# The eighth pass of an attention loop, written out without the work for a ninth

### What does this kernel compute?

```python
def _phi(x, rf, m):
    norms_sq = jnp.sum(x * x, axis=-1, keepdims=True)
    proj = jnp.einsum('bhtd,md->bhtm', x, rf)
    scale = jnp.exp(-norms_sq * 0.5) / math.sqrt(m)
    return jnp.concatenate([jnp.cos(proj), jnp.sin(proj)], axis=-1) * scale
...
def heads(w):
    return (x @ w.T).reshape(B, T, H, Dh).transpose(0, 2, 1, 3)
Q, K, V = (heads(wq), heads(wk), heads(wv))
Qf = _phi(Q, rf, m)
Kf = _phi(K, rf, m)
KV = jnp.einsum('bhnd,bhnv->bhdv', Kf, V)
QKV = jnp.einsum('bhnd,bhdv->bhnv', Qf, KV)
K_sum = jnp.sum(Kf, axis=2)
Z = jnp.maximum(jnp.einsum('bhnd,bhd->bhn', Qf, K_sum)[..., None], 1e-06)
out = (QKV / Z).transpose(0, 2, 1, 3).reshape(B, T, D)
return out @ wo.T
```

### What was edited?

The loop of each compute engine runs seven passes (Fori from 0 to LAST = 7), and the eighth is written out with plans K_LAST and Q_LAST, which hold the `n 0`, `p 0` and `o` pieces alone. The tables that tell which semaphore frees a bank, and at which count, have a second version for that pass. The queue of SyncE loads weights in six passes and stores in eight; it waits for two fewer weight loads of each kind at the end.

```diff
@@ -622,6 +622,26 @@
                  ("p", 1, 0, 0, MM), ("p", 1, 1, 0, MM), ("p", 1, 2, 0, MM), ("n", 1),
                  ("p", 2, 0, 0, MM), ("p", 2, 1, 0, MM), ("p", 2, 2, 0, MM), ("v", 0), ("v", 1), ("v", 2)]
 
+        LAST = JP - 1
+
+        K_LAST = [[x for x in step if x[0] == "n" or x[:2] == ("p", 0)] for step in K_PLAN]
+        Q_LAST = [[x for x in step if x[0] == "o"] for step in Q_PLAN]
+
+        def is_last(j):
+            return isinstance(j, int) and j == LAST
+
+        def k_plan(j):
+            return K_LAST if is_last(j) else K_PLAN
+
+        def q_plan(j):
+            return Q_LAST if is_last(j) else Q_PLAN
+
+        def pairs(eng, body):
+
+            with eng.Fori(0, LAST) as j:
+                body(j)
+            body(LAST)
+
         def readers(pieces):
 
             found = []
@@ -638,31 +658,39 @@
 
         READ = readers(piece for step in K_PLAN + Q_PLAN for piece in step)
         NG = len(READ)
+        LAST_READ = readers(piece for step in K_LAST + Q_LAST for piece in step)
         START_READ = readers(START)
         NS = len(START_READ)
 
-        FREAD = [(s_r, NT + 12, 0)]
-        for t in range(NT + 2):
-            FREAD += [(s_r, NT + 12, t + 1)] if t + 1 < NT else []
-            FREAD += [(s_exp[x[1]], 1, 0) for x in K_PLAN[t] if x[0] == "n"]
-        for i in range(6):
-            FREAD += [(s_r, NT + 12, NT + 2 * i), (s_r, NT + 12, NT + 2 * i + 1)]
-            FREAD += [(s_exp[x[1]], 1, 0) for x in Q_PLAN[i] if x[0] == "n"]
+        def angle_readers(k_steps, q_steps):
+
+            found = [(s_r, NT + 12, 0)]
+            for t in range(NT + 2):
+                found += [(s_r, NT + 12, t + 1)] if t + 1 < NT else []
+                found += [(s_exp[x[1]], 1, 0) for x in k_steps[t] if x[0] == "n"]
+            for i in range(6):
+                found += [(s_r, NT + 12, NT + 2 * i), (s_r, NT + 12, NT + 2 * i + 1)]
+                found += [(s_exp[x[1]], 1, 0) for x in q_steps[i] if x[0] == "n"]
+            return found
+
+        FREAD = angle_readers(K_PLAN, Q_PLAN)
+        LAST_FREAD = angle_readers(K_LAST, Q_LAST)
         NU = NT + 12
         NE = len(FREAD)
         FS = 3
         assert NG % 3 == 0 and NS % 3 == 0 and NE % 3 == 0 and NU % 2 == 0
-        UNIT = [f for f in range(NE) if FREAD[f][0] is s_r]
-        NORM = {m: [f for f in range(NE) if FREAD[f][0] is s_exp[m]][0] for m in range(2)}
-
-        def use(piece):
+        UNITS = {last: [f for f in range(len(r)) if r[f][0] is s_r] for last, r in ((False, FREAD), (True, LAST_FREAD))}
+        NORMS = {last: {m: f for m in range(2) for f in range(len(r)) if r[f][0] is s_exp[m]}
+                 for last, r in ((False, FREAD), (True, LAST_FREAD))}
+
+        def use(piece, j=None):
 
             key = {"w": lambda: (s_wlo, (4, 0, 2)[piece[1]] + piece[2]),
                    "p": lambda: (s_vt, piece[2]) if piece[1] == 2 else (s_lo[piece[1]], piece[2]),
                    "v": lambda: (s_vs, piece[1]), "o": lambda: (s_ot, piece[1])}[piece[0]]()
             where = [[g for g, r in enumerate(table) if r[0] is key[0] and r[2] == key[1]]
-                     for table in (READ, START_READ)]
-            return where[0][0], (where[1][0] if where[1] else None)
+                     for table in (LAST_READ if is_last(j) else READ, START_READ)]
+            return (where[0][0] if where[0] else None), (where[1][0] if where[1] else None)
 
         def chunk(c):
             first, number = CH[c]
@@ -670,7 +698,7 @@
 
         def filled(eng, j, piece):
 
-            g, g0 = use(piece)
+            g, g0 = use(piece, j)
             eng.wait_ge(s_gen, g0 + 1 if j is None else j * NG + NS + g + 1)
             return gen[(g0 if j is None else g) % 3]
 
@@ -693,16 +721,23 @@
             sp.wait_ge(s_gen, 6)
             for m in (1, 2, 0):
                 sp.dma_start(w_raw[:, m, :], (wq, wk, wv)[m][P:2 * P, :]).then_inc(s_raw[m], 16)
-            with sp.Fori(0, JP) as j:
-                nxt = sp.snap((j + 2) % JP)
+            def load_weights(j):
                 for m in (1, 2, 0):
 
                     sp.wait_ge(s_gen, j * NG + NS + use(("w", m, 1))[0] + 1)
-                    sp.dma_start(w_raw[:, m, :], (wq, wk, wv)[m][bass.ds(nxt * P, P), :]).then_inc(s_raw[m], 16)
+                    sp.dma_start(w_raw[:, m, :], (wq, wk, wv)[m][bass.ds(j * P + 2 * P, P), :]).then_inc(s_raw[m], 16)
+
+            def store(j):
                 sp.wait_ge(s_ot, j * 3 + 6)
                 sp.dma_start(o_scr[bass.ds(j, 1), :, :].rearrange("a p n -> p (a n)"), ot[:, :]).then_inc(s_st, 16)
+
+            with sp.Fori(0, JP - 2) as j:
+                load_weights(j)
+                store(j)
+            for j in range(JP - 2, JP):
+                store(j)
             for m in range(3):
-                sp.wait_ge(s_raw[m], 16 * (JP + 2))
+                sp.wait_ge(s_raw[m], 16 * JP)
             sp.wait_ge(s_st, 16 * (JP + 1))
 
         @block.gpsimd
@@ -739,8 +774,8 @@
                 if kind == "n":
 
                     m = piece[1]
-                    act.wait_ge(s_fea, 2 if j is None else j * NE + FS + NORM[m] + 1)
-                    nc.scalar.activation(es[:, m, :, :], fea[1 if j is None else NORM[m] % 3][0:TR, 0:2 * NT].rearrange(
+                    act.wait_ge(s_fea, 2 if j is None else j * NE + FS + NORMS[is_last(j)][m] + 1)
+                    nc.scalar.activation(es[:, m, :, :], fea[1 if j is None else NORMS[is_last(j)][m] % 3][0:TR, 0:2 * NT].rearrange(
                         "p (t h) -> p t h", h=2), ACT.Exp, bias=c_ln[0:TR, 0:1], scale=-0.5).then_inc(s_exp[m], 1)
                 elif kind == "w":
                     m, b = piece[1:]
@@ -776,11 +811,12 @@
             for piece in START[6:]:
                 read(None, piece)
 
-            with act.Fori(0, JP) as j:
+            def pair(j):
                 def rounded(n, rows, size):
                     act.wait_ge(s_sc, j * NU + n + 1)
-                    act.wait_ge(s_fea, j * NE + FS + UNIT[n] + 1)
-                    nc.scalar.activation(ub[n % 2][0:rows, 0:size], fea[UNIT[n] % 3][0:rows, 0:size],
+                    f = UNITS[is_last(j)][n]
+                    act.wait_ge(s_fea, j * NE + FS + f + 1)
+                    nc.scalar.activation(ub[n % 2][0:rows, 0:size], fea[f % 3][0:rows, 0:size],
                                          ACT.Identity, bias=c_round[0:rows, 0:1]).then_inc(s_u, 1)
 
                 def sincos(n, rows, size, sin_out, cos_out):
@@ -797,7 +833,7 @@
                         if t - 1 >= 2:
                             act.wait_ge(s_kv, j * NT + t - 2)
                         sincos(t - 1, TR, 512, kf[k][:, 1, :], kf[k][:, 0, :])
-                    for piece in K_PLAN[t]:
+                    for piece in k_plan(j)[t]:
                         read(j, piece)
 
                 act.wait_ge(s_kl, j * NT + NT)
...
@@ -966,13 +1006,13 @@
                     pe.wait_ge(sem_, j * per + n + 1)
                     pe.wait_ge(s_vs, j * 3 + 3)
                 else:
-                    sem_, per, n = READ[g - 3]
+                    sem_, per, n = (LAST_READ if is_last(j) else READ)[g - 3]
 
                     pe.wait_ge(sem_, j * per + per + n + 1)
 
             def free_fea(j, f):
 
-                sem_, per, n = FREAD[(f - 3) % NE]
+                sem_, per, n = (LAST_FREAD if is_last(j) and f >= 3 else FREAD)[(f - 3) % NE]
                 pe.wait_ge(sem_, j * per + n + 1 + (per if f >= 3 else 0))
 
             PASSES = ((0, 0), (0, 1), (1, 0))
@@ -986,15 +1026,15 @@
                         bank = fea[1]
                         pe.wait_ge(s_sq[m], 3)
                     else:
-                        free_fea(j, NORM[m])
-                        bank = fea[NORM[m] % 3]
+                        free_fea(j, NORMS[is_last(j)][m])
+                        bank = fea[NORMS[is_last(j)][m] % 3]
                         pe.wait_ge(s_sq[m], j * 3 + 3 + (0, 3)[m])
                     for t in range(NT):
                         ins = nc.tensor.matmul(bank[0:TR, 2 * t:2 * t + 2], sq[:, t * TR:(t + 1) * TR], hsel[:, :],
                                                start=True, stop=True)
                     ins.then_inc(s_fea, 1)
                     return
-                g, g0 = use(piece)
+                g, g0 = use(piece, j)
                 bank = gen[(g0 if j is None else g) % 3]
                 if kind != "p" or piece[3] == 0:
                     free(j, g0 if j is None else g)
...
@@ -1111,7 +1152,7 @@
                         output(i // 2 - 1, i % 2)
                     if i < 6:
                         angles(i // 2, i % 2)
-                    for piece in Q_PLAN[i]:
+                    for piece in q_plan(j)[i]:
                         do(j, piece)
                     if i == 0:
 
@@ -1121,6 +1162,8 @@
                                 ins = nc.tensor.transpose(acc[h][:, f * DV:(f + 1) * DV], kvt[:, h, f * P:(f + 1) * P],
```

(15 more changed lines are left out.)

### What did one profiled run look like?

The page is one execution under the profiler, slowest core; times in us unless marked ns, Lnnn a source line. Parts: engine busy times, 40 slices in busy tenths (PEclk is TensorE's granted clock), DMA queues, the critical chain, the costliest instruction groups (busy, mean ns, idle before and its releaser), DMA issues. The chain is left out here.

```text
span 1750.9 us, 29843 instructions
## 1 busy us (share of the span) xinstructions
PE 1471.4 (84%) x9990; PEld 1205.4 (69%) x9991; DVE 1007.9 (58%) x2005; ACT 744.6 (43%) x1181; POOL 144.8 (8%) x250
## 2 busy tenths in 40 slices
PE   1887978759999999999999999999567972799994
PEld 1676766547887968788696877969545862666662
DVE  5776767545547384564737557373515658355553
ACT  2323232244556455555655556465300006345553
POOL 3343433300000000000000000000100000000000
PEclk9999999979999999999999999999877995899996
DMA  4212122250000000000000000000433434112221
GB/s 130 78 59 87 58 73 71 64 198 1 25 27 24 0 27 24 27 24 27 24 0 27 24 27 24 7 32 12 161 136 113 122 111 186 64 65 75 75 75 47
DMA packets 50915, 106.34 MB, mean 61 GB/s; under 512 B 15489, under 2 KB 29739, under 8 KB 50884
## 3 DMA queue, kind: packets, MB, share of 16 engines
q1 hardware_dynamic: 50884, 105.95, 18.5%
HBM read 73.85 MB, written 32.09 MB: 61 GB/s over the span
## 5 line engine op out<-in xcount | busy, mean ns | idle before, releaser
L1021 PE MATMUL a_psg<-a_x,a_wt 128*128 128x500 f32 (+1 forms) x1872 | 398.8, 364 | 14.0 <-DVE a_x L886 11.8
L1021 PEld LDWEIGHTS a_psg<-a_x,a_wt 128*128 128x128 f32 x1872 | 321.4, 195 | 72.5 <-issue 16.9
L897 DVE SCALAR_TENSOR_TENSOR a_r<-a_u,a_psf 125x512 f32<-125x512 f32 (+2 forms) x176 | 110.6, 628 | 183.8 <-ACT a_u L783 183.4
L379 DVE TENSOR_SCALAR n_ohs<-n_iotas,n_edget 125x1256 bf16<-125x1256 int16 x236 | 130.8, 554 | 66.6 <-issue 52.2
L783 ACT ACTIVATE a_u<-a_psf,a_cround 125x512 f32<-125x512 f32 (+2 forms) x176 | 112.9, 646 | 121.3 <-PE a_psf L1089 104.8
L1103 PEld LDWEIGHTS a_psa<-a_kv,a_qf 128*125 128x125 f32 x1280 | 145.3, 189 | 2.0
L1103 PE MATMUL a_psa<-a_kv,a_qf 128*125 128x65 f32 x1280 | 145.1, 271 | 0.0
L472 PE MATMUL n_psa<-n_ohd,n_ohs 125*128 125x75 bf16 x2320 | 108.4, 209 | 37.0 <-DVE n_ohd L382 33.6
L472 PEld LDWEIGHTS n_psa<-n_ohd,n_ohs 125*128 125x128 bf16 x2320 | 96.4, 105 | 43.9 <-DVE n_ohd L382 41.7
L1372 PE MATMUL o_pst<-o_wt,o_oh 128*125 128x512 f32 x480 | 118.0, 406 | 3.9 <-DVE o_oh L1291 3.9
L282 ACT ACTIVATE n_sums<-n_psa 125x375 f32<-125x375 f32 x100 | 43.0, 482 | 180.0 <-PE n_psa L478 176.8
(11 more groups left out here) (274 smaller groups left out, 2375.1 us busy)
## 6 DMA issues: line engine op xcount, KB each, us to landing
f_araw<-at_scr SPq DMA_DIRECT2D x12, 610.4 KB
at_scr<-n_at SPq DMA_DIRECT2D x50, 122.1 KB
n_xin<-in_x_dram SPq DMA_DIRECT2D x12, 500.0 KB
o_of<-o_scr SPq DMA_DIRECT2D x12, 500.0 KB, 11.7
o_x<-in_x_dram SPq DMA_DIRECT2D x12, 500.0 KB
f_xin<-x_scr SPq DMA_DIRECT2D x12, 500.0 KB
a_wraw<-in_L_mix_wk_dram SPq DMA_DIRECT2D x10, 512.0 KB, 3.6
a_wraw<-in_L_mix_wv_dram SPq DMA_DIRECT2D x10, 512.0 KB, 3.5
```

The costliest lines, as they stand in the source:

```text
L379: nc.vector.tensor_scalar(oh_s[par][:, h, :], iota_s[:, :], edge_t[:, 0, bass.ds(c, 1)], None, ALU.is_equal)
L897: nc.vector.scalar_tensor_tensor(out=r, in0=u, scalar=ROUND, in1=fea[UNIT[n] % 3][0:rows, 0:size], op0=ALU.subtract, op1=ALU.subtract).the ...
L1021: ins = nc.tensor.matmul(bank[:, 0:size], wt[:, m, pw, k, :], xa[:, px, k, o:o + size], start=(n == 0), stop=(n == MM - 1))
```

### What were the times without the change?

| | |
|---|---|
| time, median of 3 runs | 1753.68 us (1752.07 to 1754.65) |
| span of the profiled execution | 1750.9 us |
| PE busy | 1471.4 us, 84% |
| DVE busy | 1007.9 us, 58% |
| ACT busy | 744.6 us, 43% |
| weight loads in the loop (wk), first and last issue | 451.2 and 1175.8 us |
| last store of the attention stage issued | 1240.41 us |

### Did it help?

The edit hardly moved the run time (-0.37%).

The changed kernel took 1746.2 us, the median of 13 runs (1737.91 to 1750.03), where the kernel before took 1752.07 us in 13 runs (1749.33 to 1757.71). The ratio is 0.9963, with a 95% interval of 0.9952 to 0.9975: faster by 0.37%, about 6 us. The profiled execution spans 1745.8 us where the one before spanned 1750.9.

A forecast was written before the change was run, and what follows sets the result against it. TensorE bounds the last pass's second half; 33 us leave it, but exposed waits make it 42 us from 59.66. With 2 us of first half, 19.5 us less, minus 1 us for cold code: 1735.0 us (1730.5 to 1741.5).

The forecast's parts named there:

- What was removed: Second half of the eighth pass: unused key and value projections (28.5 us), norms (2.24), transposes (2.7) leave TensorE, 33 us.
- The first half: Eighth pass, first half: sixteen weight transposes (2.4 us), four ScalarE copies and four VectorE subtractions go, about 2 us sooner.
- Exposed chains: Eighth pass, second half: output products wait for sine and cosine, transposes for VectorE; about 42 us where it took 59.66.
- The clock: Eighth pass, second half: matmuls that stay keep their durations, measured at granted clock 0.99, about 30 us on TensorE.
- The way to the other side: Eighth pass: idle TensorE halves the clock for its last 40 us; 1753.7 - 19.5 + 20 + 3, 1757 us; slower 0.02.
- Straight code: Written-out eighth pass: code met cold takes 1 us off the gain.

### Why was the prediction wrong?

It forecast 1735.0 us (1730.5 to 1741.5), with a chance of 0.96 for faster. The kernel was faster, by 0.37%, but at 1746.2 us the gain was a third of the forecast. The main cause is TensorE's clock: the second half of the written-out pass ran at a granted clock of 0.60 instead of 0.99. With 41 matmuls added there that nobody reads, so that the half ran at 1.00, the pass is 22.0 us shorter than in the kernel before; as the changed kernel ran it, it is 6.3 us shorter. The forecast was 18.5.

**What was removed, right.** The two projections of a ninth pair, its norms, its value and weight transposes left TensorE's queue: 398 matmul records of the second half became 215.

**The first half, right.** The forecast was 2 us for the weight transposes and copies; it fell from 43.88 to 41.30 us, by 2.6. Part of that is luck of the clock, which dipped at the end of this half in the kernel before (0.78 in the window from 1178 us) and not in the changed one. With such a dip the same code took 42.35 to 42.51 us in three runs, so the removed work alone is worth between 1.4 and 2.6 us.

**Exposed chains, right in kind and close in size.** The forecast said that each output product would wait for sine and cosine, and each output transpose for the scaling, and put the second half at 42 us for it, instead of the 30 us of bare work. Three of the six products waited so, and all three transposes. With matmuls that nobody reads in those waits, so that the clock stayed at 1.00, the half took 40.19 us.

**The clock, the step that failed.** The sum took the durations of the kernel before for every matmul that stays, and thus full clock; the fall to half was named only as the way to the other side, at a chance of 0.02. At the granted clock of 0.60 the six output products took 31.0 us where they had taken 18.1 (three of 3.60, one of 3.61, two of 1.86). The last four sets of angles took 8.9 us for 5.1, the output transposes 2.8 for 1.6. Together that is 17.9 us; 15.8 us of it came back when the waits were filled (55.95 to 40.19 us). The rest cost next to nothing, because at full clock the chains leave more to wait for: the six places, open or filled, come to 12.2 us there and to 10.5 us in the changed kernel. The kernel with the filled waits took 1727.91 us, a ratio of 0.9869 (0.9846 to 0.9891) to the kernel before: 24 us by the medians, of which 22.0 us lie in the pass (103.54 to 81.51).

**What made the clock fall: in the main TensorE's waits.** Before, TensorE waited 0.2 us in this half. After, it waited 10.5 us in six places, the first 3.14 us long, since the projections that ran in them were gone. Filling only the first wait moved the fall to the second one (1741.95 us); filling all but the first left one product of the six at half clock (1734.24 us). The same 41 wide matmuls of 500 columns put where TensorE did not wait left the half at 0.82, and with their own work on the path they brought no time (1749.93 us, 0.9998 of the kernel before); filling the same six waits with products of 65 columns gave 0.88 and 1734.55 us (0.9911). Where the work stands is thus shown to count; the length of a wait alone does not settle it, and the kind and amount of work may have a part, which these runs do not separate. The Trainium skill, "TensorE: Matmul & The Clock Gate", section "Part 1: The HAM clock gate (the "warmup" mystery)", says that the default state is throttled and that activity releases it. The trace agrees in part: 1.00 with TensorE busy before the wait at 1183.4, 0.50 after it, and 1.00 again from 1196; but TensorE then worked from 1204.94 to about 1214 without a gap at 0.50. The Trainium skill, "TensorE: Matmul & The Clock Gate", section "HAM oscillation — how this bites in real kernels", describes bursts of matmuls shorter than the DMA waits between them, so that each burst starts at half clock; here the work between two waits was longer than the waits, 7 to 9 us against 0.80 to 2.06, and the clock still stayed down over the last four products.

**The way to the other side** was this very mechanism, priced at 1757 us: the clock at half for the last 40 us, 30 us of products doubled, 10 us of that inside waits, and 3 us for straight code. It came true at 1746.2 us. The doubling was not full, as the first two sets of angles still ran at full clock and a part of one product too (4.68 us): it added 17.9 us of work and not 30. Only some 2 us of that, not 10, fell inside waits, so two errors of the forecast partly cancelled, and the clock cost 15.8 us where 20 were written. The 3 us for straight code did not appear; the second half at full clock was 40.19 us and not 42; and the median of the kernel before was 1752.07 us in 13 runs, not 1753.7. The chance of 0.02 covered slower outcomes alone; the range left no room for a fall that eats only part of the gain.

**Straight code, a small miss.** The forecast took 1 us off the gain for code met for the first time. No run shows such a cost. Written out with all its work, the kernel took 1750.09 us, a ratio of 0.9987 (0.9977 to 0.9996) to the kernel before, so it cost nothing and may have given 0.7 us in the pass.

### What carries over to other kernels?

When work leaves a stage that TensorE bounds, ask what then stands in TensorE's waits: if nothing does, price the matmuls that remain at half clock as well as at full, and let the forecast cover both. Read the granted clock of the stage after the change before blaming the chain of waits. If the waits cannot be closed with useful work, matmuls without a reader in exactly those waits can pay: 41 of them, about 10 us of work, took this kernel from 1746.2 to 1727.91 us (0.9963 to 0.9869 of the kernel before), and the same number off the waits took it to 1749.93 us (0.9998).

### What did the runs show of the hardware that was not expected?

- The clock did not come back by busy time alone. In the changed kernel TensorE worked from 1204.94 to about 1214 without a gap in the trace, and every 2 us window of it shows 0.50; with the first wait alone filled it rose in the window from 1198 us, behind a shorter stretch of the same kinds of work (1190.78 to 1199.04), and with the narrow fillers it was back at 1.00 in the window from 1198 us, after a fall in that from 1186. What decides that is left open.
- A wait of 1.34 us stood ahead of a fall (first wait filled), and one of 1.22 us ahead of another (narrow fillers), while the clock stayed at 1.00 over the waits of 0.24 to 0.85 us that remained with all six filled. But with the wide fillers off the waits a product behind a wait of 1.34 us and one behind 1.48 us took 3.68 us each, at full clock, so the length of the last wait does not decide it alone.
- Of the changed kernel's 13 runs the fastest by far, 1737.91 us, also had the highest mean granted clock over the span, 0.920. The other twelve took 1744.3 to 1750.03 us at 0.909 to 0.915.
- Around the norms of the queries, where TensorE runs twenty records of 2 columns in 2.24 us, the clock dipped in some profiles (the kernel before, and four of the six runs) and stayed at 1.00 in others with the same code up to there. Such a dip cost 1.0 to 1.2 us: 42.35 to 42.51 us for the first half with it in three runs, 41.30 without.
